# A two-layer model on eight cores: a bf16 table of the second layer's weights, attention heads in pairs, and weight conversions spread otherwise

## What was changed

Layer 1: a table `wl1` in memory holds 104 weights in bf16. The 40 of `wo1` and `w2` are cast into it memory to memory by GpSimd in the experts' second pass, and the other 64 are cast into the ring in chunk 0, as before, and stored from there by SyncE. Every other use loads bf16 from the table on SyncE's queue, and chunk 0 keeps one set of `wo` for both pairs of its tiles, where it loaded two. Heads: the quarters of two heads go in turn; the numerators are copied by VectorE and the denominators by ScalarE, and one reciprocal and one product serve both heads on 128 partitions; VectorE applies the mask. Conversions: 14, 13 and 45 of them in the shared expert, latents and heads, where it was 24, 8 and 40; most of those in the shared expert wait on its down tiles, and the 48 halves go over 36 tiles of the first pass, where it was 24.

```diff
-CV_SH, CV_LAT, CV_HEADS = 24, 8, 40
+CV_SH, CV_LAT, CV_HEADS = 14, 13, 45
...
 def pool_shared(g, t, s, aps, dram):
...
+    first = n
     while n < CV_SH:
+        if n > first:
+            g.wait_ge(s["v_ev"], 3 * (n - first))
         convert(g, s, aps, dram, n)
         n += 1
...
 def pe_heads(te, t, s):
...
-                te.wait_ge(s["d_n"], a - 1)
+                te.wait_ge(s["d_cn"], a - 1)
+                te.wait_ge(s["a_dn"], a - 1)
             if i >= 2 * q:
-                te.wait_ge(s["g_mk"], 2 * a + i - 2 * q + 1)
+                te.wait_ge(s["d_mk"], 2 * a + i - 2 * q + 1)
...
+def act_denominator(a, t, s, j):
...
+        a.copy(t.den[b % 2][num, :], t.acc[n % 2][den, :]).then_inc(s["a_dn"], 1)
...
+def dve_numerator(v, t, s, j):
...
+        v.tensor_copy(t.num[b % 2][num, :], t.acc[n % 2][num, :]).then_inc(s["d_cn"], 1)
...
+def dve_divide(v, t, s, j):
...
+        v.reciprocal(t.rc[b % 2][:], t.den[b % 2][:]).then_inc(s["d_rc"], 1)
...
+        v.tensor_mul(t.ao[b % 4][:], t.num[b % 2][:], t.rc[b % 2][:]).then_inc(s["d_n"], 1)
...
 def pool_heads(g, t, s, aps, dram, top):
...
-            g.wait_ge(s["s_ex"], n + 1)
-            g.tensor_mul(diag, diag, t.mask2[:]).then_inc(s["g_mk"], 1)
         if (cv - CV_SH - CV_LAT) * 320 < CV_HEADS * (n + 1) - 1:
             convert(g, s, aps, dram, cv)
...
 def pool_experts(g, t, s, aps, dram, top):
...
-        if n < 2 * (N_CONV - N_WHOLE):
+        if n < min(N_HALF, j * N_HALF // 36 + 1):
             convert_half(g, s, aps, dram, n)
             n += 1
-        elif NT - 19 <= j < NT - 19 + N_EARLY:
-            load_weight(g, t, s, aps, j - (NT - 19))
+        elif j >= NST:
+            for kind, k in TABLED[i:i + (2 if j == NST else 1)]:
+                if i >= 2:
+                    g.wait_ge(s[f"wc{i % 2}"], 16 * (i // 2))
+                g.dma_start(out=dram["wl1"][WAT[kind] + k], in_=aps[kind][k]).then_inc(s[f"wc{i % 2}"], 16)
+                i += 1
...
+def sp_weight(sp, t, s, dram, n):
...
+    sp.dma_start(out=t.pool[n % NPOOL][:], in_=dram["wl1"][row(n)]).then_inc(s[f"pw{n % NPOOL}"], 16)
...
 def sp_l1(sp, t, s, aps, dram):
...
+    for n in range(len(STREAM)):
+        if n + AHEAD < len(STREAM) and n + AHEAD not in CAST_NO:
+            sp_weight(sp, t, s, dram, n + AHEAD)
+        if n in CAST_NO:
+            store_weight(sp, t, s, dram, n)
```

More of the change, by code:

```diff
@@ L316, in alloc_all @@
     t.mask2 = sb(nc, rr, "mask2", [128, 2, 128], BF16)
+    t.den, t.num = [[sb(nc, rr, f"{n}{i}", [128, QG], F32) for i in range(2)] for n in ("den", "num")]
     rg = region(lay, t.gt_at)
@@ L411, in sp_ln0 @@
             if q >= 2:
-                sp.wait_ge(s["p_raw"], 4 * (q - 1))
+                sp.wait_ge(s["p_raw"], 4 * (q - 1) + 1)
             sp.dma_start(out=t.xf[q % 2][:], in_=x_in[:, :, qs(q)]).then_inc(s[f"xf{q % 2}"], 16)
@@ L419, in zero_slots @@
 def zero_slots(sp, t, s, dram):
-    sp.wait_ge(s["v_z"], 1)
+    sp.wait_ge(s["v_k"], 1)
     for j in range(0, NST, 3):
@@ L426, in dve_ln0 @@
 def dve_ln0(v, t, s):
-    v.memset(t.zero[:], 0.0).then_inc(s["v_z"], 1)
+    v.memset(t.zero[:], 0.0).then_inc(s["v_k"], 1)
     v.memset(t.eps_row[:], 1e-5)
@@ L452, in act_ln0 @@
 def act_ln0(a, t, s):
-    a.wait_ge(s["v_k"], 1)
+    a.wait_ge(s["v_k"], 2)
     for it in range(17):
@@ L470, in pe_ln0 @@
     te.wait_ge(s["const"], 16 * (NCONST - 1))
-    te.wait_ge(s["v_k"], 2)
+    te.wait_ge(s["v_k"], 3)
     for kc in range(8):
@@ L474, in pe_ln0 @@
                          start=(kc == 0), stop=(kc == 7))
-    last.then_inc(s["p_ws"], 1)
+    last.then_inc(s["p_raw"], 1)
     for it in range(16):
@@ L518, in dve_route_a @@
 def dve_route_a(v, t, s, ch):
-    v.wait_ge(s["p_ws"], 1)
-    v.wait_ge(s["p_raw"], 16)
+    v.wait_ge(s["p_raw"], 17)
     v.wait_ge(s["s_rs"], 16)
@@ L647, in wait_converted @@
         for i in range(4):
-            g.wait_ge(s[f"ch{i}"], 16 * (N_CONV - N_WHOLE) * 2 // 4)
+            g.wait_ge(s[f"ch{i}"], 16 * N_HALF // 4)
 NCV = 3
-CV_SH, CV_LAT, CV_HEADS = 24, 8, 40
+CV_SH, CV_LAT, CV_HEADS = 14, 13, 45
 N_WHOLE = CV_SH + CV_LAT + CV_HEADS
+N_HALF = 2 * (N_CONV - N_WHOLE)
 def pe_shared(te, t, s):
@@ L676, in pe_shared @@
             pe_route(te, t, s)
-    te.wait_ge(s["sdw"], 16)
+    te.wait_ge(s["sdw"], 64)
     te.wait_ge(s["v_h"], 64)
@@ L743, in pool_shared @@
     n = 0
-    while n < 4:
-        convert(g, s, aps, dram, n)
-        n += 1
     for mc in range(NWB, 16):
         load_shared(g, t, s, aps, mc)
[L749 to L758, removed]
+        if mc in (4, 5, 15):
             convert(g, s, aps, dram, n)
             n += 1
-    while n < CV_SH - 6:
-        convert(g, s, aps, dram, n)
-        n += 1
+        elif mc == 6:
+            g.dma_start(out=t.wq[:], in_=aps["wq"]).then_inc(s["wlat"], 16)
+            g.dma_start(out=t.wkv[:], in_=aps["wkv"]).then_inc(s["wlat"], 16)
+        elif mc == 7:
+            g.dma_start(out=t.krw[:], in_=aps["krope"]).then_inc(s["wlat"], 16)
+        elif mc == 8:
+            pool_scatter(g, t, s, dram)
+        elif mc == 10:
+            g.dma_start(out=t.krwp[:], in_=aps["krope_p"]).then_inc(s["wlat"], 16)
+        elif mc >= 11:
+            if mc == 11:
+                g.wait_ge(s["scat"], 16 * 32)
+                g.wait_ge(s["p_xt"], 16)
+            part = slice(4 * (mc - 11), 4 * (mc - 11) + 4)
+            g.dma_start(out=t.sd_sb[:, part, :], in_=aps["sdw"][:, part, :]).then_inc(s["sdw"], 16)
     g.wait_ge(s["p_gu"], 128)
@@ L908, in pool_lat, with quarter @@
         g.tensor_add(t.rk[:, quad, qs(q)], t.rp[i % 2][:], t.rr[i % 2][:]).then_inc(s["g_rk"], 1)
-        if i % 2 == 0:
-            convert(g, s, aps, dram, CV_SH + i // 2)
+        if i < CV_LAT:
+            convert(g, s, aps, dram, CV_SH + i)
 def piece(g):
-    h, r = g // 20, g % 20
-    q = 0 if r < 2 else 1 if r < 6 else 2 if r < 12 else 3
-    return h, q, r - q * (q + 1)
+    hp, r = g // 40, g % 40
+    q = 0 if r < 4 else 1 if r < 12 else 2 if r < 24 else 3
+    r -= 2 * q * (q + 1)
+    n = 2 * (q + 1)
+    return 2 * hp + r // n, q, r % n
+def quarter(h, q):
+    return 8 * (h // 2) + 2 * q + h % 2
 def tiles_of(q, i):
@@ L934, in piece_end @@
 def piece_end(a):
-    q = a % 4
-    return 20 * (a // 4) + (q + 1) * (q + 2)
+    q = a // 2 % 4
+    return 40 * (a // 8) + 2 * q * (q + 1) + 2 * (q + 1) * (a % 2 + 1)
 def task_base(hp):
@@ L1041, in pe_heads @@
             h, q, i = piece(j)
-            a = 4 * h + q
+            a = quarter(h, q)
             if i == 0 and a >= 2:
-                te.wait_ge(s["d_n"], a - 1)
+                te.wait_ge(s["d_cn"], a - 1)
+                te.wait_ge(s["a_dn"], a - 1)
             if i >= 2 * q:
-                te.wait_ge(s["g_mk"], 2 * a + i - 2 * q + 1)
+                te.wait_ge(s["d_mk"], 2 * a + i - 2 * q + 1)
             else:
@@ L1065, in act_heads, with rows_of @@
                      scale=SCALE).then_inc(s["s_ex"], 1)
+        if g >= LAG + 1:
+            act_denominator(a, t, s, g - LAG - 1)
+    for j in range(319 - LAG, 320):
+        act_denominator(a, t, s, j)
+def act_denominator(a, t, s, j):
+    h, q, i = piece(j)
+    if i == 2 * q + 1:
+        n = quarter(h, q)
+        b = n // 2
+        num, den = rows_of(h)
+        a.wait_ge(s["p_av"], piece_end(n))
+        if b >= 2:
+            a.wait_ge(s["d_rc"], b - 1)
+        a.copy(t.den[b % 2][num, :], t.acc[n % 2][den, :]).then_inc(s["a_dn"], 1)
+def rows_of(h):
+    return (slice(0, 64), slice(64, 128))[::1 - 2 * (h % 2)]
 def dve_heads(v, t, s):
@@ L1071, in dve_heads, with dve_mask @@
         dve_task(v, t, s, 0, k)
-    for g in range(320 + LAG):
+    for g in range(320 + LAG + 3):
         if g < 320 and task_at(g):
             dve_task(v, t, s, *task_at(g))
[L1075 to L1088, removed]
+        if 1 <= g < 321:
+            dve_mask(v, t, s, g - 1)
+        if LAG <= g < 320 + LAG:
+            dve_numerator(v, t, s, g - LAG)
+        if g >= LAG + 3:
+            dve_divide(v, t, s, g - LAG - 3)
+def dve_mask(v, t, s, j):
+    h, q, i = piece(j)
+    if i >= 2 * q:
+        step = 512 if i == 2 * q else 256
+        diag = t.expT[j % NE][:, 0:2 * step].rearrange("p (k c) -> p k c", k=2)[:, :, 0:128]
+        v.wait_ge(s["s_ex"], j + 1)
+        v.tensor_mul(diag, diag, t.mask2[:]).then_inc(s["d_mk"], 1)
+def dve_numerator(v, t, s, j):
+    h, q, i = piece(j)
+    if i == 2 * q + 1:
+        n = quarter(h, q)
+        b = n // 2
+        num, den = rows_of(h)
+        v.wait_ge(s["p_av"], piece_end(n))
+        if b >= 2:
+            v.wait_ge(s["d_n"], b - 1)
+        v.tensor_copy(t.num[b % 2][num, :], t.acc[n % 2][num, :]).then_inc(s["d_cn"], 1)
+def dve_divide(v, t, s, j):
+    h, q, i = piece(j)
+    if i == 2 * q + 1 and h % 2 == 1:
+        b = quarter(h, q) // 2
+        v.wait_ge(s["a_dn"], 2 * b + 2)
+        if b >= 2:
+            v.wait_ge(s["d_n"], b - 1)
```

(119 more changed lines are left out.)

4 lines of the change are left out of this document (removed).

## What the kernel has to compute

```python
def layer0(x):                                    # x: one sequence, 2048 x 1024
    xn = _layernorm(x)
    # latent attention: 16 heads of 64 + 32 rotary, causal
    kv_c = rms(xn @ W_kv) * g_kv;  q_c = xn @ W_q
    k = [kv_c @ W_kdec, rope(xn @ W_krope)];  v = kv_c @ W_vdec
    q = [q_c @ W_qdec, rope(q_c @ W_qrope)]
    s = softmax(causal(q k^T * scale)) v @ W_o
    # 8 experts, 2 for each token, and a shared expert
    idx = top_k(xn @ gate_w.T, 2);  c = sigmoid(logits[idx])
    eo  = (silu(xn @ gate_e) * (xn @ up_e)) @ down_e       # 1024 -> 2048 -> 1024
    so  = (silu(xn @ shared_gate) * (xn @ shared_up)) @ shared_down
    return x + s * silu(sum_e c_e * eo + so)

def layer1(x):
    xn = _layernorm(x)
    K, V, R = mix_k(xn) @ Wk.T, mix_v(xn) @ Wv.T, sigmoid(mix_r(xn) @ Wr.T)
    S = scan over the positions (state = state * decay + K)
    s = (R * (S * first + K) * V) @ Wo.T
    return x + s * silu(relu(xn @ W1 + b1) @ W2 + b2)      # 1024 -> 4096 -> 1024
```

## Baseline

| | |
|---|---|
| time, median of 3 runs (lowest, highest) | 3208.15 us (3173.66, 3346.45) |
| profiled execution's own time | 3219.59 us |
| its span on the slowest core (all cores) | 3218.0 us (3178.8 to 3218.0) |
| TensorE busy in matmuls | 2624.8 us, 82% of the span |
| VectorE, ScalarE, GpSimd busy | 36%, 25%, 27% |
| chain that ended last | TensorE 58%, DMA 24%, VectorE 5%, issue 5%, ScalarE 4% |

### One profiled run, no edit

The page is one execution under the profiler, slowest core; times in us unless marked ns, Lnnn a source line. Parts: engine busy times, 40 slices in busy tenths (PEclk is TensorE's granted clock), DMA queues, the critical chain, the costliest instruction groups (busy, mean ns, idle before and its releaser), DMA issues.

```text
span 3218.0 us, 38453 instructions; the slowest of 8 cores (3178.8 to 3218.0 us)
## 1 busy us (share of the span) xinstructions
PE 2624.8 (82%) x12636; PEld 1228.8 (38%) x12636; DVE 1173.3 (36%) x1573; ACT 810.8 (25%) x1187; POOL 864.6 (27%) x1214
## 2 busy tenths in 40 slices
PE   6587959988878767877999898997496986986997
PEld 6333424433333233333444444443243433433443
DVE  3311101368788621211222222222643433443422
ACT  2111100137666711111111111112324114114121
POOL 0032000223223222333333233333232332332322
PEclk9998989999899888988999999999698988998999
DMA  7997994657687878899544647765697997997996
GB/s 188 175 219 145 121 142 105 91 83 119 109 122 108 165 123 196 167 185 185 163 148 138 216 145 240 227 192 148 149 165 141 192 170 146 191 173 143 175 166 118
DMA packets 193103, 506.14 MB, mean 157 GB/s; under 512 B 54801, under 2 KB 60434, under 8 KB 177170
## 3 DMA queue, kind: packets, MB, share of 16 engines
q0 software_dynamic: 145040, 389.74, 66.0%
q1 hardware_dynamic: 47874, 113.94, 11.4%
HBM read 1054.76 MB, written 172.75 MB: 381 GB/s over the span
## 4 chain that ended last, share of the span: by engine, by line
PE 58%; DMA 24%; DVE 5%; issue 5%; ACT 4%; POOL 2%; another core or an unknown queue 1%; SPq 0%; DVEq 0%; ACTq 0%; POOLq 0%
DMA gu_sb<-wgu_bf,widx 9%; PE ps L1175 8%; PE ps L1188 7%; PE ps L1567 7%; PE ps L1202 6%; DMA pool<-wo 4%; PE ps L1534 4%; PE ps L1518 3%; PE ps L666 3%; PE ps L672 3%; DMA xt<-xtok 3%; ACT expT L1064 3%; DMA shared<-so 2%; PE ps L684 2%; DVE rc L1083 2%
## 5 line engine op out<-in xcount | busy, mean ns | idle before, releaser
L1175 PE MATMUL ps<-gu_sb,xT 128*128 128x512 bf16 x1248 | 331.8, 414 | 115.5 <-DMA gu_sb<-wgu_bf,widx 114.4
L1275 DVE TENSOR_TENSOR h<-sge,ps 128x512 bf16<-128x512 f32 x156 | 107.3, 688 | 742.1 <-PE ps L1188 742.1
L1064 ACT ACTIVATE expT<-ps,neg 128x1024 bf16<-128x1024 f32 (+1 forms) x320 | 299.4, 984 | 155.7 <-PE ps L1033 152.5
L1215 ACT ACTIVATE sge<-ps 128x512 f32<-128x512 f32 x156 | 93.1, 597 | 895.2 <-PE ps L1175 859.9
L1202 PE MATMUL ps<-dn_sb,hT 128*128 128x512 bf16 x1248 | 301.3, 385 | 17.2 <-DMA dn_sb<-wdn_bf,widx 16.1
L1287 POOL DMA_INDIRECT gu_sb<-wgu_bf,widx x156 | 154.9, 993 | 589.8 <-PE ps L1188 550.3
L1188 PE MATMUL ps<-gu_sb,xT 128*128 128x512 bf16 x1248 | 304.5, 388 | 0.0
L1442 POOL DMA_DIRECT2D pool<-w x256 | 136.9, 553 | 442.7 <-PE ps L1474 140.3
L1567 PE MATMUL ps<-pool,h 128*128 128x512 bf16 x1024 | 229.6, 388 | 21.2 <-DMA pool<-w 12.1
L1175 PEld LDWEIGHTS ps<-gu_sb,xT 128*128 128x128 bf16 x1248 | 126.8, 104 | 293.7 <-issue 172.4
L1050 PE MATMUL ps<-expT,V 128*128 128x512 bf16 (+3 forms) x640 | 185.2, 373 | 62.8 <-DVE ao L1087 42.3
(11 more groups left out here) (236 smaller groups left out, 3338.5 us busy)
## 6 DMA issues: line engine op xcount, KB each, us to landing
pool<-w POOLq DMA_DIRECT2D x256, 256.0 KB, 11.4
wgu_bf<-wgu POOLq DMA_DIRECT2D x48, 1024.0 KB, 13.9
wdn_bf<-wdn POOLq DMA_DIRECT2D x24, 1024.0 KB
pool<-wo POOLq DMA_DIRECT2D x96, 256.0 KB, 15.2
xs<-x_slots SPq DMA_DIRECT2D x78, 256.0 KB
y_slots<-y SPq DMA_DIRECT2D x39, 512.0 KB
wgu_bf<-wgu POOLq DMA_DIRECT2D x32, 512.0 KB
y_part<-y SPq DMA_DIRECT2D x23, 512.0 KB
```

The source lines that it names most:

```text
L1064: a.activation(t.expT[g % NE][:, 0:w], t.sc[g % 2][:, 0:w], AF.Exp, bias=t.neg10[:], scale=SCALE).then_inc(s["s_ex"], 1)
L1175: last = te.matmul(t.pb[n % 2], t.xT[j % 2][:, kc, :], t.gu_sb[c][:, 0, kc, :], start=(kc == 0), stop=(kc == 7))
```

## Measured

Faster: a run takes 1.5% less time than it did.

The changed kernel takes 3146.76 us in the median (3122.64 to 3157.44, 4 runs) against 3207.27 us before: a ratio of 0.9853, 95% interval 0.9806 to 0.9900. That is about 60 us faster by the medians, where 150 us were forecast, and 7 us above the range; a time within 2% of before had been given a chance of 0.09.

What follows compares the result with a forecast made beforehand. TensorE, busy for 82% of the span, was taken to set the time, with the gain in its waits. The terms, 105 + 35 - 10 + 25 + 15 - 15 - 5 = 150 us off, gave 3055 us, range 2965 to 3140 us.

Steps and rivals of the forecast that it cites:

- the step that failed: Heads: half the reciprocals and short copies freeing the accumulators take 35 us off; masks queued behind reciprocals on VectorE give back 10 us.
- the second term: Heads: masks that now queue behind reciprocals on VectorE may give back 10 us.
- a step that was priced at a few microseconds: Latents and heads: more conversions there may add 5 us.
- the step that was mis-sized: Layer 1: weights loaded from the table from chunk 1 on, fewer waits in chunk 0; 105 us off.
- a second set of `wo`: Layer 1, chunk 0: the longest wait, 43.0 us for the second set of these weights, loses its cause.
- The down tiles: Shared expert: ten conversions fewer, and those paced, save 25 us of the 40.8 us waiting on evictions held up by stores.
- The experts: Experts' gathers: thinner halves in the first pass save some 15 us; 40 new casts in the second cost about 15 us.

## Afterwards

### Why the forecast was too fast

The kernel is 1.5% faster because layer 1 no longer casts every weight in each of its four chunks: with the table and the spread halves alone the ratio was 0.9866 (0.9806 to 0.9927), against 0.9853 (0.9806 to 0.9900) for the whole change, and layer 1 took 911 us instead of 987 us on the slowest core. All the rest cancels in the profiled executions: 51 us won up to the end of the shared expert and 21 us in the experts and the gap ahead of them, 49 us lost in the heads and 23 us in the latents. Against the terms of the forecast, which added up to 150 us, the heads came out 74 us worse, layer 1 29 us and the latents 18 us, and the stretch ahead of the down tiles and the experts 47 us better; the spans of the slowest cores differ by 76 us and the medians by 60 us.

**The heads, the step that failed.** The forecast took 35 us off for half as many reciprocals and short copies that free the accumulators, and 10 us back for masks that queue behind reciprocals. The heads grew by 49 us instead. The waits for the products did go, but the second term was seven times too small: the waits for masks grew by 70 us. The forecast had counted VectorE's work, which did fall (344 to 289 us), where TensorE waits for the one instruction that it needs next. Before, TensorE waited 42.3 us for products and 18.5 us for masks; after, 88 us for masks alone. The stage's 49 us are 37 us more of idle TensorE and 12 us more in the same matmuls at a lower granted clock (0.88, before 0.91). The forecast had the queue of VectorE right and its price wrong. A mask takes 297 ns on VectorE in the mean and 667 ns on GpSimd, but on VectorE, in the wait that the timeline shows, it started only when a reciprocal of 3.34 us, a product, a copy and four casts ahead of it were done. With the masks alone put back on GpSimd, the wait for them fell to 34 us and the heads became 33 us shorter in the mean of five cores (0, 2, 4, 6 and 7); with the reciprocal cut to 64 columns and the masks left on VectorE it fell to 37 us, and the longest single wait from 4.7 to 1.9 us. Only some 14 us of the shorter stage are idle time in either of these two kernels, since waits for q's rotary part came up; 19 and 24 us are the same matmuls at a higher granted clock, and why it was higher is not shown. With the masks on GpSimd and the old counts of conversions the heads took 401 to 403 us, 27 us less than before in the mean, 14 us of it idle time: the halved reciprocals and short copies do gain there, if less than the 35 us of the forecast. The Trainium skill, on the page "TensorE: Matmul & The Clock Gate", section "Architectural detail: the array is 16× 32×32, not 1× 128×128", says that VectorE's queue of 8 is strictly first in, first out; the timeline agrees, with two masks that were ready at 806.43 us and began at 809.40 us, behind the reciprocal and six shorter instructions.

**The conversions in the heads, a step that was priced at a few microseconds.** The forecast gave 5 us for more conversions in latents and heads together. In the heads they hold TensorE up through other transfers: the 128 KB ones that carry q's rotary part landed after 29.9 us in the median for one of the two buffers, where it was 10.4 us before. GpSimd stood 252 us there for earlier conversions to land, and for none before. The mean load of the DMA engines in the stage does not settle it (a share of 0.74 to 0.77 before and 0.77 to 0.85 after, but 0.90 to 0.93 in a kernel without such waits), and which transfers stood ahead of which was not read. With the masks on GpSimd, TensorE waited 20 to 44 us for the rotary part on the five cores with 45 conversions in the heads, none with 40, and 53 to 62 us with 50; the heads took 433 to 461, 401 to 403, and 478 to 492 us. GpSimd's own masks then stood behind conversions too, at the end of the stage: TensorE waited 8.9 us for the last ones with 45 (slowest core) and 12.9 us with 50 (core 0). In these three kernels the counts in the stages ahead differ as well, so the backlog that the heads begin with is not told apart from the count inside them. Moving the masks had a second effect that the forecast did not see: GpSimd's wait for each exponential had paced the conversions. With that wait alone put back, and the masks left on VectorE, the same transfers landed after 5 to 7 us, and the heads were 11 us shorter in the mean.

**The latents.** They grew by 23 us. The chain of waits shows why: GpSimd adds up the rotary parts and issues the rotary weights, and stood for its conversions first. The longest pieces of the chain in this stage after (start, us, what):

```profile
532.53 25.82 DMA wgu_bf<-wgu
...
558.86 28.20 DMA wgu_bf<-wgu
...
587.57 27.92 DMA wgu_bf<-wgu
...
617.39 27.90 DMA qrwp<-qrope_p
```

Before, this stretch of the chain was matmuls of TensorE. With 8 conversions in the latents, in every second step, the stage took 143 us again.

**Layer 1, the step that was mis-sized.** 105 us were forecast and 76 us measured. For chunks 1 to 3 the forecast held: from the end of chunk 0's products with `w2` on, the slowest core took 581 us where it was 663 us, 82 us less, and about 73 us of TensorE's waits for weights there were all but gone. SyncE's queue moved 229.31 MB in 23.1% of the span, about 316 MB per millisecond, the rate that was counted on. What failed is chunk 0, where a wait of 43.0 us for a second set of `wo` was said to lose its cause. It did, and the chunk still took 330 us, where it was 323 us. In it TensorE waited for `wo` before, and for weights from the table after:

```profile
PE ps L1474 <- DMA pool<-wo: 70.3, 3, 43.0
...
PE ps L1603 <- DMA pool<-wl: 20.4, 2, 14.2
```

Besides these 20.4 us, TensorE now waits 26.4 us there for VectorE, which combines the outputs of the experts and of the shared expert and itself waited 30.4 us for the latter's loads, and 17.8 us, where it was 9.1 us, for the norm behind that: 35 of the 43 us came back as another wait that the first had covered, since VectorE had waited 28.5 us for these loads before too. It also waits 16.1 us for `wv`, where it was 1.3 us. SyncE, which stores the 64 weights of this chunk into the table, waited 65.4 us for its own stores there; what the stores cost the chunk was not tried alone.

**What was right.** The down tiles were to gain 25 us and gained 24.5, with the wait behind stores down from 40.8 to 16.9 us. Put back to 24 conversions with another pace, they took 195 to 202 us, so that term belongs to the number and the pace of the conversions. The experts were to come out even, and with 40 casts on the queue of the gathers they took 10 us less. Not forecast at all: the stretch ahead of the down tiles ended 26 us earlier on the slowest core; which part of the shared expert's new order did that was not tried alone.

### What to carry to other kernels

When work moves to another engine, price it by when it starts there: what stands ahead of it in that engine's order, and whether the engine that sets the time waits for it. A wait that is taken away often covers another one in the same stretch, so look at what else has to arrive there before counting all of it. And an instruction that is removed may have been what paced the transfers behind it; a bulk of transfers costs what waits for the small ones beside it.

### What was not expected of the hardware

- The reciprocal over 512 columns took 3353 ns on 64 partitions (from PSUM, before) and 3343 ns on 128 (from SBUF, after), so one over both heads halves VectorE's time for it (214.6 us before, 103.6 us for 31 of the 32 after) and leaves the single block just as long.
- The 128 KB transfer of q's rotary part landed after 5 to 7 us in the median with 45 conversions that were paced, after 23.0 and 29.9 us with 45 that were not, and after 45.84 us in one case with 50 in the stage.
- GpSimd's mask, more than twice as slow as VectorE's, made TensorE wait much less (34 against 88 us), though the last 8.9 us of that were spent behind a conversion that GpSimd stood for.
